# Pair products leave in two GpSimd transfers of 120 and 8 partitions, with tiny loads in between

**Profile.** How to read it: one execution, slowest core, us unless ns; L and a number is a source line. 1 busy time by engine, 2 the same in 40 slices (tenths; PEclk the granted TensorE clock), 3 DMA queues, 4 the chain that set the end, 5 groups by cost and what they waited for, 6 DMA issues and landing times.

```text
span 152.2 us, 5811 instructions
## 1 busy us (share of the span) xinstructions
PE 126.0 (83%) x2584; PEld 116.3 (76%) x2584; DVE 73.6 (48%) x178; ACT 70.3 (46%) x153; POOL 3.7 (2%) x10
## 2 busy tenths in 40 slices
PE   0569684977499899999998999999998999998620
PEld 0558674966499789999897899999988999988620
DVE  4042724337026367365564664746655656374320
ACT  3053351543163733745666437375565264744410
POOL 1000000000000002000000010000000100000010
PEclk9999999999659999999999999999999999999995
DMA  4999999999999999999999999999999999999313
GB/s 156 443 429 436 422 418 433 429 414 306 425 426 421 415 432 420 420 421 437 421 421 425 425 418 420 427 432 432 429 418 429 418 416 403 419 418 425 151 73 145
DMA packets 5529, 59.62 MB, mean 392 GB/s; under 512 B 592, under 2 KB 592, under 8 KB 1552
## 3 DMA queue, kind: packets, MB, share of 16 engines
q1 hardware_dynamic: 4752, 56.63, 89.3%
q0 software_dynamic: 768, 2.88, 4.9%
HBM read 28.31 MB, written 31.19 MB: 391 GB/s over the span
## 4 chain that ended last, share of the span: by engine, by line
PE 76%; issue 7%; DMA 6%; ACT 4%; DVE 2%; SPq 1%; POOLq 0%; DVEq 0%
PE gram_ps L179 37%; PE tr_ps L157 31%; PE tr_ps L192 7%; DMA tile_x<-in_x_dram 6%; DVE pairs L261 2%; ACT gram L244 2%; ACT gram L239 1%; ACT xT L230 1%; SPq L117 1%; POOLq L45 0%; DVEq L45 0%; DVEq L254 0%; POOLq L89 0%
## 5 line engine op out<-in xcount | busy, mean ns | idle before, releaser
L157 PE MATMUL tr_ps<-ident,tile_x 128*128 128x128 f32 x432 | 57.2, 286 | 10.3 <-DMA tile_x<-in_x_dram 6.9
L179 PE MATMUL gram_ps<-xT 128*53 128x52 f32 x2048 | 58.8, 216 | 6.3 <-issue 6.3
L179 PEld LDWEIGHTS gram_ps<-xT 128*53 128x53 f32 x2048 | 54.4, 131 | 11.8 <-issue 11.5
L157 PEld LDWEIGHTS tr_ps<-ident,tile_x 128*128 128x128 f32 x432 | 49.4, 146 | 12.8 <-issue 11.2
L230 ACT COPY xT<-tr_ps 128x512 f32<-128x512 f32 x64 | 39.4, 639 | 40.0 <-PE tr_ps L157 39.3
L230 DVE COPY xT<-tr_ps 128x384 f32<-128x384 f32 x64 | 34.5, 557 | 40.6 <-PE tr_ps L157 38.3
L239 DVE COPY gram<-gram_ps 117x416 f32<-117x416 f32 x16 | 9.5, 592 | 22.2 <-PE gram_ps L179 22.2
L239 ACT COPY gram<-gram_ps 117x416 f32<-117x416 f32 x16 | 8.1, 505 | 25.5 <-PE gram_ps L179 25.5
L244 DVE COPY gram<-gram_ps 26x416 f32<-26x416 f32 x32 | 18.7, 584 | 0.8
L192 PE MATMUL tr_ps<-ident,gram 117*128 117x117 f32 x104 | 14.0, 285 | 3.0 <-ACT gram L244 1.7
L244 ACT COPY gram<-gram_ps 26x416 f32<-26x416 f32 x32 | 15.9, 496 | 0.7
(11 more groups left out here) (1 smaller groups left out, 0.1 us busy)
## 6 DMA issues: line engine op xcount, KB each, us to landing
out_dram<-tile_x SPq DMA_DIRECT2D x16, 1728.0 KB, 35.8
tile_x<-in_x_dram SPq DMA_DIRECT2D x15, 1728.0 KB, 18.4
out_dram<-pairs POOLq DMA_DIRECT2D x4, 702.0 KB, 12.2
tile_x<-in_x_dram SPq DMA_DIRECT2D x1, 896.0 KB, 4.6
tile_x<-in_x_dram SPq DMA_DIRECT2D x1, 832.0 KB, 6.2
```

Of the source, the lines that this page charges most:

```text
L157: last = nc.tensor.transpose(tr_ps[fill % 2][:, half, f - f0, :], tile_x[slot][:, f, :], ident[:])
L179: last = nc.tensor.matmul(gram_ps[g][HALF_ROW * h:HALF_ROW * h + half_rows, q, 0:half_cols], two.rearrange("p b f -> p (b f)")[:, 1:HALF * ...
```

**Starting point.**

- time, median of 3 (lowest to highest): 153.96 us (153.94 to 154.0)
- the profiled execution: time, span: 154.02 us, 152.2 us
- TensorE busy: 126.0 us (83% of the span)
- VectorE, ScalarE, GpSimd busy: 73.6, 70.3, 3.7 us
- tile loads and stores (hardware queue q1): 4752 packets, 56.63 MB, 89.3% of 16 DMA engines
- pair stores (GpSimd's queue q0): 768 packets, 2.88 MB, 4.9%
- mean DMA rate over the span: 392 GB/s

**Computes.**

```python
def reference(r_embeddings):                       # (2048, 27, 128) f32
    interactions = jnp.einsum('bfd,bgd->bfg', embeddings, embeddings)
    flat_interactions = interactions[:, _TRIU_I, _TRIU_J]      # triu_indices(27, k=1)
    flat_embeddings = embeddings.reshape(B, -1)
    return jnp.concatenate([flat_embeddings, flat_interactions], axis=1)
```

**Modification.** A pair buffer leaves in two transfers, of partitions 0 to 119 and of 120 to 127. Before the first one GpSimd issues a load of 5 x 2 x 4 numbers from the input into a scratch buffer, and between the two a load of 4 x 2 x 4 numbers. The first of these loads stands ahead of the wait for the turn's copies, the second behind the large transfer. The semaphore of each pair buffer now counts 32 per super-tile, and SyncE waits at the end for the tiny loads too.

```diff
+FIRST_ENGINE = 5
...
+        steer_to = sb("steer_to", [16, 2 * supers, 2, 8])
...
             for s in range(min(2, supers)):
-                sp.wait_ge(pairs_stored[s], 16 * ((supers - s + 1) // 2))
+                sp.wait_ge(pairs_stored[s], 32 * ((supers - s + 1) // 2))
+            sp.wait_ge(steered, 16 * 2 * supers)
...
+            def steer(n, count):
+
+                pool.dma_start(steer_to[0:count, n, :, 0:4], x[0:count, 0:2, 0:4]).then_inc(steered, 16)
+
+            def store_pairs(s, p0, p1):
+                dst = out[bass.ds(s * P * SUPER, P * SUPER)].rearrange("(t b) n -> t b n", b=GROUP)
+                pool.dma_start(dst[p0:p1, :, flat:flat + n_pairs],
+                               pairs[s % 2][p0:p1]).then_inc(pairs_stored[s % 2], 16)
...
+            most = P - P // 16
             for s in range(supers):
+                steer(2 * s, FIRST_ENGINE)
                 for u in (units - 2, units - 1):
                     wait_fill_copied(pool, turn_fill(s, u))
-                dst = out[bass.ds(s * P * SUPER, P * SUPER)].rearrange("(t b) n -> t b n", b=GROUP)
-                pool.dma_start(dst[:, :, flat:flat + n_pairs], pairs[s % 2][:]).then_inc(pairs_stored[s % 2], 16)
+                store_pairs(s, 0, most)
+                steer(2 * s + 1, 9 - FIRST_ENGINE)
+                store_pairs(s, most, P)
...
-                    eng.wait_ge(pairs_stored[s % 2], 16 * (s // 2))
+                    eng.wait_ge(pairs_stored[s % 2], 32 * (s // 2))
```

More of the change, by code:

```diff
@@ L72, in build @@
         pairs_stored = [sem(f"pairs_stored{s}") for s in range(2)]
+        steered = sem("steered")
         def pass_fill(m, u):
```

**Outcome.** The kernel now needs 0.89% more time.

The changed kernel takes 155.16 us (median of six runs, 154.94 to 155.8) against 153.95 us (six runs, 153.44 to 154.11): 1.2 us slower, a ratio of 1.0089 (95% interval 1.0065 to 1.0113). The profiled execution took 155.28 us, with a span of 153.5 us against 152.2.

The account below looks back on a forecast made before the run. TensorE's chain was taken to bound the kernel from 52 to 140 us, so only the end could move: earlier data against two more issues, 0.5 us saved, up to 1.0, giving 153.4 us (8 in 10 between 152.7 and 154.3).

Parts of the forecast that it names:

- the late engine: In the end, one DMA engine of sixteen still moves tile stores; leaving it out brings its backlog forward some 5 us.
- the data of the large transfer ends at 149.8 instead of 151.0 us: Last pair transfer: without the late engine's eight partitions (45 KB), the 120 partitions' data ends at 149.8, not 151.0 us.
- the two issues behind the large one: On GpSimd at the end: up to 1.2 us each, third issue at 149.0, data ending at 150.5 us, not 151.0.
- The forecast's own way to a slower kernel: At the end: wrong engine left out, or full small-transfer delays land eight partitions at about 154.5 us; slower 0.18.
- The sum: At the kernel's end, earlier large-transfer data against two more issues behind it: 0.5 us saved, up to 1.0.

**Why the prediction was wrong.**

**The main cause.** The forecast was 153.4 us (152.7 to 154.3), and the changed kernel took 155.16. Its last transfer, of 120 partitions, moves in its first two microseconds at about half the rate of the one of 128 before, and nothing is left beside it to hide that. Its packets of 4212 bytes take a median of 314 ns in the first microsecond, against 182 in the kernel before; the engines are as busy as before (a share of 0.93 against 0.99) and move 173 GB/s against 369. From its first packet to the last data it takes 3.61 us. With the last pair buffer alone put back to one transfer of 128 partitions, its two tiny loads left out, and everything else of the change kept, the data took 2.14 us and the kernel 153.28 us: 1.9 us below the changed kernel's 155.16, and a ratio of 0.9936 (0.9903 to 0.9969) to the kernel before. The first three super-tiles' share of the change is thus a gain, and the last one's a loss larger than that. The profiled span of this variant is 2.56 us shorter than the changed kernel's: 1.47 are the data, 0.17 the rest behind the last pair copy, and 0.92 a copy that came earlier, with TensorE's clock up. So the clock, told of below, has a part in the 1.9 us.

**Right: the late engine, and that the change leaves it out.** The forecast read one engine of sixteen as late by its stores, and expected the first three split transfers to bring its backlog forward by some 5 us. The last store packet ended at 145.02 us instead of 149.29, 4.3 us earlier. Neither half of the change does this by itself: with the split and no tiny loads it ended at 149.61 us, with the tiny loads and no split at 149.48. The Trainium skill, "DMA: Bandwidth & Descriptors", section "Why a DMA increments its semaphore by 16 and not by 1", says that GpSimd's path puts a transfer whose partitions don't spread over all 16 engines on consecutive engines from a round-robin cursor. The traces agree as far as they go: 120 partitions left in 15 equal shares (15 closing packets of 2808 bytes, where 128 have 16), and only with the tiny loads in between did the backlog vanish; they don't show the engines' numbers.

**Wrong: "the data of the large transfer ends at 149.8 instead of 151.0 us".** This step took the rate of the old burst for a transfer of another shape. The data ended at 151.73 us, and the small transfer's at 151.96: of the 1.9 us, 0.5 came with a later first packet (148.36 us against 147.89), and the rest is slower data. The split without the tiny loads has the same low rate (216 GB/s at a share of 0.98), so the tiny loads aren't its cause; a split at 112 partitions begins at 297 GB/s, so not every split is as slow. The same page of the Trainium skill, section "The descriptor swizzle", says that in a 1 MiB transfer to 128 partitions each engine writes one port of SBUF. By its list, engines with eight consecutive partitions each would share ports; that is a reading, carried over to reads, and no run here shows the ports. The burst's cost is measured, its mechanism isn't.

**Mis-sized: the two issues behind the large one.** The forecast gave each up to 1.2 us. They stood 0.57 to 0.68 us apart, so the last one was issued at 148.27 us instead of about 149.0. What the tiny loads do cost showed elsewhere: with them alone, and the pairs in one transfer, the kernel took 154.49 us, 0.65 above the kernel before; the one behind the last transfer landed after it, and there is more time between landing and end. The forecast's own way to a slower kernel was that the wrong engine is left out, or that the small transfers' full delays make the last eight partitions land late. The right engine was left out; the eight partitions did land after the old end (152.54 us against 151.76), but their data ended only 0.23 us behind that of the 120, so the large transfer was what made them late.

**Left out: the close of the program.** From the last landing to the end of the span it was 0.44 us in the kernel before and 0.94 in the changed one. It was 0.61 us with the split alone, 0.78 with the tiny loads alone, and 0.82 with the last transfer whole, where no tiny load stands near the end. So this loss isn't the tiny loads' alone. The trace puts it on GpSimd: its closing DRAIN instruction ended 0.71 us after the last landing, 0.49 behind SyncE's, and in the kernel before 0.22 us after it, together with SyncE's. What keeps GpSimd wasn't found.

**Left out: what the late engine hid.** The forecast held the end of the last pair copy fixed. In the kernel before, an end 0.8 us earlier gained nothing: with nine more transposes keeping TensorE busy, the profiled copy ended 0.83 us earlier and the time stayed at 153.97 us, because the late engine still worked to 151.17 us. Once it is no longer late, the end follows the last pair copy, and so the chain through TensorE. In the changed kernel's profile the granted clock fell to 0.50 (1.2 GHz instead of 2.4) at 143.1 us, after TensorE had waited for copies for 1.69 us before 141.15 and for 0.24 us before 143.11, and the last 13 transposes took 2.82 us instead of 1.77. The kernel before has the same waits (1.69 and 0.23 us), and its clock fell only at 148.3. With the same nine transposes in the changed kernel, its profiled clock stayed up through the turn, and the time was 154.55 us: 0.6 less by the medians, about 1.0 less by the ratios to the kernel before (1.0089 to 1.0025, interval 1.0001 to 1.0049). So the clock is a second cause, of 0.6 to 1.0 us. It isn't the main one: with the clock up the time from the last copy to the end stayed at 7.1 us, and of all variants only the one with the last transfer whole was faster than the kernel before. Four other variants, none with the extra transposes, kept the clock up in that stretch of their profiles, so the fall isn't shown to follow from the change.

**The sum** was -1.2 us for the late engine and +0.7 for the issues behind. In the two profiles it became +0.27 us of data (the engine's relief less the slower burst), +0.50 at the close, +0.34 for the pair copy's end, +0.18 for the rest.

**What to carry to other kernels.**

A transfer's rate belongs to its shape: before a store that nothing hides is recut, measure the new cut's rate by itself, by share beside GB/s, since a high share at a low rate meant here that packets got longer and not that engines lacked work. Use a cut that relieves a late engine where other work hides its price, and send the last transfer whole: here that turned +1.2 us into -0.6 by the medians. Where a late engine sets the end, as here, variations of the compute chain stay hidden until it is cured, and then they show.

**What the runs showed of the hardware that was not expected.**

- 128, 112 and 120 partitions of the same buffer, with at most one DMA engine still busy with tile stores, gave packets of 182, 196 and 314 ns for 4212 bytes (medians of those that start in the first microsecond). The three profiled last bursts of 120 (the change, the change with nine more transposes, the split without the tiny loads) agree within 1 ns.
- Beside the stream of tile loads and stores the same packets took 167 ns in the median with either cut: there the price of the split doesn't show.
- The program's close after the last landing took 0.44 us with one GpSimd transfer per super-tile, 0.61 with two (120 and 8, or 112 and 16), 0.78 with the tiny loads alone, 0.82 with the last transfer whole, and 0.94 with all of the change.
